# An edge-message kernel: three layers on four cells of the array, a reordered end of the edge loop, and a variance about a centre

## What was changed

The three layers run in cells of 64 (or 32) rows by 64 columns of the array, four matmuls of 256 columns in two banks of PSUM; the input features are laid out for it. A fourth-layer matmul is left out where a group has no edges. In the last groups, one add to the nodes stands ahead of the one-hots, both halves of the fourth layer ahead of the strip sums, and five of nine polynomial parts of tile `early` ahead of the last add, the others behind it. The back maps of tile `early - 1` move behind the last linear map, and the last tile uses banks and buffers of its own, its products with `x` ahead of its wait. Each tile's outputs are now copied and squared in parts by ScalarE, with sums taken in the same instructions; the squares of the scalars are about a centre (the mean of tile 0), so the pass over all nodes behind the loop, VectorE's `add_up`, and the first of two folds are gone. The table for the square root is loaded behind the last linear map.

```diff
-        rbf_slots = keep("rbf", [P, 4 * P])
-        rbf = [rbf_slots[32 * s:32 * (s + 1), :] for s in range(SLOTS)]
+        rbf_slots = keep("rbf", [P, 2, 2 * P])
+        rbf = [rbf_slots[C * (s % 2):C * (s % 2 + 1), s // 2, :] for s in range(SLOTS)]
...
+        layers_ps = ps("layers_ps", [P, 2, 4 * P])
+        hid_ps, tile_ps = layers_ps[:, :, 0:2 * P], layers_ps[:, :, 2 * P:4 * P]
...
-                rows = slice(32 * u, 32 * (u + 1))
-                nc.tensor.matmul(hid_ps[:, :], w_m1[rows, :], rbf[u],
-                                 start=True, stop=True).then_inc(mm1, 1)
+                for r in range(2):
+                    rows = slice(C * (u % 2) + 32 * r, C * (u % 2) + 32 * (r + 1))
+                    nc.tensor.matmul(hid_ps[:, r, :], w_m1[rows, :], rbf[u][32 * r:32 * (r + 1), :],
+                                     start=True, stop=True).then_inc(mm1, 1)
+
+            def in_cells(weights, done):
+
+                clear(pe, cells_cleared)
+                for q in range(2):
+                    for h in range(2):
+                        rows = slice(h * C, (h + 1) * C)
+                        nc.tensor.matmul(hid_ps[q * C:(q + 1) * C, h, :], weights[rows, rows],
+                                         hid[rows, q * 2 * P:(q + 1) * 2 * P], start=True, stop=True).then_inc(done, 1)
...
+                    if k is not None and u == 0:
+                        at_least(pe, node.o_squared, k)
+                    if k is not None and u == 1:
+                        pe.wait_ge(node.sq_done, k + 1)
                     layer1(ni, nu)
...
                     layer4(g, u, 0)
+                    if not ahead:
+                        layer4(g, u, 1)
                 if ahead:
                     layer2(ni, nu)
...
                 if ahead:
                     layer3(ni, nu)
-                if here:
+                if here and ahead:
                     layer4(g, u, 1)
+                if k is not None and u in (0, SLOTS - 1) and ahead:
+                    pe.wait_ge(act3, g + 2)
+                if k is not None and u == 0:
+                    pe.wait_ge(added, g - 1)
+                    node.linear(pe, k, 0, tile_ps)
+                if k is not None and u == SLOTS - 1 and ahead:
+                    node.back(pe, k, 0, tile_ps)
                 if not (static and not 1 <= g <= G):
                     sum_strips(g - 1, (u - 1) % 2, 1)
...
                 pe.wait_ge(added, G)
-                node.linear(pe, sz.early + 1, 0, late_ps[sz.early + 1])
+                node.linear(pe, sz.early + 1, 2, late_ps[sz.early + 1])
+                node.back(pe, sz.early - 1, 0, tile_ps)
                 node.back(pe, sz.early, 1, late_ps[sz.early])
-                node.back(pe, sz.early + 1, 0, late_ps[sz.early + 1])
+                node.back_apart(pe, sz.early + 1, 2, *last_ps)
...
+                if k is not None and u == 0:
+                    node.take(act, k, 0, tile_ps, k)
+                if k is not None and u == SLOTS - 1 and not (static and g == G - 1):
+                    node.give(act, k, 0, tile_ps)
                 if not (static and not 1 <= g <= G):
                     copy_strips(g - 1, (u - 1) % 2)
...
-                node.take(act, sz.early + 1, 0, late_ps[sz.early + 1], sz.early)
+                node.take(act, sz.early + 1, 2, late_ps[sz.early + 1], sz.early)
+
+                nc.scalar.activation(node.unused[:, :], eps_col[:, 0:1], ACT.Sqrt)
+                node.give(act, sz.early - 1, 0, tile_ps)
                 node.give(act, sz.early, 1, late_ps[sz.early])
-                node.give(act, sz.early + 1, 0, late_ps[sz.early + 1])
+                node.give_apart(act, sz.early + 1, 2, *last_ps)
...
-                if not (static and g < 2):
+                if not (static and (g < 2 or g == G - 1)):
                     add_nodes(g - 2)
                 if static and g == G:
-                    for part in range(9):
+                    for part in range(5):
                         node.contract(dve, sz.early, 1, acc, part)
...
+                    if static and g == G - 2:
+                        add_nodes(g - 1)
                     make_shift(g, u)
-                if k is not None and u == 0 and not (static and k == 0):
-                    node.add_up(dve, k - 1)
...
-                node.add_up(dve, sz.early - 1)
+                for part in range(5, 9):
+                    node.contract(dve, sz.early, 1, acc, part)
                 for part in range(9):
-                    node.contract(dve, sz.early + 1, 0, acc, part)
-                for k in range(sz.early, sz.tiles):
-                    node.add_up(dve, k)
+                    node.contract(dve, sz.early + 1, 2, acc, part)
...
+    def back_apart(self, pe, k, s, bank0, bank1):
+
+        nc, here, b = self.nc, self.x[:, bass.ds(k, 1), :, :], self.b[s]
+        nc.tensor.matmul(bank1, self.w_self[:, 1, :], here[:, 0, 1:4, :], start=True, stop=False)
+        nc.tensor.matmul(bank0, self.w_self[:, 0, :], here[:, 0, 0, :], start=True, stop=False)
+        pe.wait_ge(self.b_done, 2 * k + 1)
+        nc.tensor.matmul(bank1, self.w_back[:, 1, :], b[:, 1:4, :], start=False, stop=True).then_inc(self.o_vectors, 1)
+        pe.wait_ge(self.b_done, 2 * k + 2)
+        nc.tensor.matmul(bank0, self.w_back[:, 0, :], b[:, 0, :], start=False, stop=True).then_inc(self.o_done, 1)
...
     def give(self, act, k, s, bank):
-        nc = self.nc
+        nc, out = self.nc, self.outputs(k)
...
         act.wait_ge(self.o_done, k + 1)
-        nc.scalar.activation(self.outputs(k), bank[:, :, :].rearrange("p (b e) n -> p b (e n)", b=2),
-                             ACT.Copy).then_inc(self.o_out, 1)
-        nc.scalar.activation(self.a_sq[s][:, :, :], bank[:, 1:4, :], ACT.Square,
-                             accum_out=self.o1_squares[:, bass.ds(k, 1)]).then_inc(self.o_squared, 1)
...
+        nc.scalar.activation(out[:, 0, 0:P], bank[:, 0, 0:P], ACT.Copy, accum_out=self.moments[:, 0, bass.ds(k, 1)])
+        nc.scalar.activation(out[:, 0, P:2 * P], bank[:, 0, P:2 * P], ACT.Copy)
+        nc.scalar.activation(out[:, 1, :], bank[:, 1, :], ACT.Copy)
+        nc.scalar.activation(bank[:, 0, P:2 * P], bank[:, 0, P:2 * P], ACT.Square,
+                             accum_out=self.moments[:, 2, bass.ds(k, 1)])
+        nc.scalar.activation(bank[:, 1, :], bank[:, 1, :], ACT.Square,
+                             accum_out=self.moments[:, 3, bass.ds(k, 1)]).then_inc(self.o_out, 1)
...
+        self.squares(act, k, s, scalars, bank[:, 0, 0:P]).then_inc(self.o_squared, 1)
...
-            nc.scalar.activation(unused[:, :], eps_col[:, 0:1], ACT.Sqrt)
-            act.wait_ge(mean_done, 1)
-            nc.scalar.activation(squares[:, 0:whole * P].rearrange("p (t n) -> p t n", n=P), o[:, 0, 0:whole, 0, :],
-                                 ACT.Square, bias=mean[:, 1:2], accum_out=total[:, 1:2]).then_inc(squares_done, 1)
```

More of the change, by code:

```diff
@@ L416, in build @@
         path = Path(misfit, misfit_made, patterns, copied, up_out, sz)
-        node = NodeWork(nc, top, sz, x, sums, parts)
+        node = NodeWork(nc, top, sz, x, sums, parts, fold_halves)
         any_pool = edges_any(nc, block, path, sz, up_dram, sums_dram, dst_pt, dst_rows, load_edges, idx, sh, rbf,
@@ L422, in build @@
         edges_near(nc, block, path, sz, up_dram, hand_in, load_edges, idx, sh, rbf, loaded, parts, lane_row, rel, strip_at,
-                   base_i, sums, node)
+                   base_i, sums, eps_col, node)
         block.gpsimd(any_pool)
@@ L428, in edges_near @@
 def edges_near(nc, block, path, sz, up_dram, hand_in, load_edges, idx, sh, rbf, loaded, parts, lane_row, rel, strip_at, base_i,
-               sums, node):
+               sums, eps_col, node):
     G = sz.groups
@@ L649, in step @@
                     node.linear(pe, sz.early, 1, late_ps[sz.early])
+                if static and k == 0 and u == SLOTS - 1:
+                    node.centre_fold(pe, tile_ps)
             with path.fast(pe):
@@ L738, in products @@
                         dve.wait_ge(by_hand[s], 16 * hand_rows[s] * (m + 1))
-                dve.wait_ge(mm4, BANKS * g + b + 1)
+                dve.wait_ge(mm4, BANKS * g + sum(tiles_of(g, q) > 0 for q in range(b + 1)))
                 nc.vector.tensor_tensor(prod[u % 2][:, t, 0::7, :], tpw_ps[b][:, 0:n, 0::3, :],
@@ L933, in layer1 @@
                 at_least(pe, act2, g)
-                rows = slice(32 * u, 32 * (u + 1))
-                nc.tensor.matmul(hid_ps[u % 2][:, :], w_m1[rows, :], rbf[u],
-                                 start=True, stop=True).then_inc(mm1, 1)
+                for r in range(2):
+                    at_least(pe, mm1, 2 * g + r)
+                    rows = slice(C * (u % 2) + 32 * r, C * (u % 2) + 32 * (r + 1))
+                    nc.tensor.matmul(hid_ps[u % 2][:, 2 * P * r:2 * P * (r + 1)], w_m1[rows, :],
+                                     rbf[u][32 * r:32 * (r + 1), :], start=True, stop=True).then_inc(mm1, 1)
```

(44 more changed lines are left out.)

155 lines of the change are left out of this document (74 added, 81 removed).

## The program it belongs to

```python
up0 = h0 @ W_up0;  up1 = einsum('ncx,cd->ndx', h1, W_up1)
r = silu(edge_rbf @ M1); r = silu(r @ M2); r = silu(r @ M3)     # 16 -> 64 -> 64 -> 64, per edge
tpw = (r @ M4).reshape(-1, 4, 64)
x0, x1 = up0[src], up1[src]                                      # the gather
m0e = tpw[:,0]*x0*sh0 + tpw[:,3]*(x1 . sh1)/sqrt(3)
m1e = tpw[:,1]*x0*sh1 + tpw[:,2]*x1*sh0
msg0, msg1 = segment_sum(m0e, dst), segment_sum(m1e, dst)
A0, A1 = msg0 @ W_lin0, msg1 @ W_lin1;  vv = sum(A1*A1, -1)
B0, B1 = polynomials of A0, vv (times A1)
o0, o1 = B0 @ WB0 + h0 @ Wsc0, B1 @ WB1 + h1 @ Wsc1
n0 = (o0 - mean(o0, nodes)) * rsqrt(var(o0, nodes) + eps) * gamma0 + beta0
n1 = o1 * rsqrt(mean(|o1|^2 / 3, nodes) + eps) * gamma1
out = layernorm(x + concat(n0, n1))
```

## Baseline

| | |
|---|---|
| profiled execution | 2069.38 us, span 2067.6 us |
| TensorE matmuls | 1855.1 us busy (90%) |
| VectorE | 1484.7 us busy (72%) |
| ScalarE | 531.3 us busy (26%) |
| GpSimd | 1474.2 us busy (71%), 504.2 us idle ahead of its gathers, 492.1 of them "issue" |
| chain that ended last | GpSimd 50%, issue 20%, TensorE 14%, VectorE 8%, DMA 4%, ScalarE 1% |
| last gather on GpSimd | starts at 1978.35 us |
| first scaled output of the last stage | 2017.12 us |

### One profiled run, no edit

How to read it: one execution, slowest core, us unless ns; L and a number is a source line. 1 busy time by engine, 2 the same in 40 slices (tenths; PEclk the granted TensorE clock), 3 DMA queues, 4 the chain that set the end, 5 groups by cost and what they waited for, 6 DMA issues and landing times.

```text
span 2067.6 us, 57538 instructions
## 1 busy us (share of the span) xinstructions
PE 1855.1 (90%) x18585; PEld 1028.6 (50%) x18585; DVE 1484.7 (72%) x3614; ACT 531.3 (26%) x1019; POOL 1474.2 (71%) x1556
## 2 busy tenths in 40 slices
PE   5989889898988989898889999999999999999974
PEld 5444444444444545444445555555555555545544
DVE  4666667667766767666767787777787787778757
ACT  3222222222221212222222222222222222222226
POOL 3777777777777777777777777777777777777720
PEclk8899999999999999999999999999999999999998
DMA  8444444444444444444444444444444444444413
GB/s 318 114 116 118 116 117 117 118 116 118 116 117 117 117 118 116 117 118 116 116 118 115 117 117 116 119 118 116 118 118 116 117 117 116 119 117 116 116 35 128
DMA packets 132037, 248.27 MB, mean 120 GB/s; under 512 B 58864, under 2 KB 73856, under 8 KB 131680
## 3 DMA queue, kind: packets, MB, share of 16 engines
q0 software_dynamic: 74256, 202.87, 34.3%
q1 hardware_dynamic: 50816, 34.46, 5.8%
q10 hardware_dynamic: 6608, 6.55, 0.9%
HBM read 230.64 MB, written 13.11 MB: 118 GB/s over the span
## 4 chain that ended last, share of the span: by engine, by line
POOL 50%; issue 20%; PE 14%; DVE 8%; DMA 4%; ACT 1%; DVEq 1%; POOLq 0%; ACTq 0%; SPq 0%
POOL near_X L540 50%; DVE near_prod L744 4%; DMA near_X<-up_rows,edges 4%; PE near_tpw_ps L580 3%; PE near_sum_ps L604 2%; PE near_hid_ps L567 2%; PE near_sum_ps L601 2%; PE near_hid_ps L562 1%; PE near_hid_ps L557 1%; DVE near_prod L740 1%; PE near_sum_ps L615 1%; PE near_tile_ps L1309 1%; DVEq L750 0%; DMA x<-x_cm_dram 0%; ACTq L309 0%
## 5 line engine op out<-in xcount | busy, mean ns | idle before, releaser
L540 POOL DMA_INDIRECT near_X<-up_rows,edges x1547 | 1462.5, 945 | 504.2 <-issue 492.1
L744 DVE TENSOR_TENSOR near_prod<-near_tpw_ps,near_X 128x384 f32<-128x384 f32 x1564 | 789.6, 546 | 0.0
L740 DVE TENSOR_TENSOR near_prod<-near_tpw_ps,near_X 128x256 f32<-128x256 f32 x782 | 325.5, 416 | 456.4 <-DMA near_X<-up_rows,edges 327.8
L670 ACT ACTIVATE near_hid<-near_hid_ps 128x512 f32<-128x512 f32 x588 | 351.1, 597 | 1059.5 <-PE near_hid_ps L567 484.5
L580 PE MATMUL near_tpw_ps<-table,near_hid 64*128 64x256 f32 x3136 | 463.4, 412 | 0.9 <-DVE near_prod L744 0.8
L580 PEld LDWEIGHTS near_tpw_ps<-table,near_hid 64*128 64x128 f32 x3136 | 280.8, 191 | 198.2 <-issue 114.8
L601 PE MATMUL near_sum_ps<-near_prod,near_hot 128*24 128x256 f32 x3130 | 252.4, 394 | 114.5 <-DVE sums L754 114.5
L604 PE MATMUL near_sum_ps<-near_prod,near_hot 128*24 128x128 f32 x9378 | 339.5, 277 | 0.0
L604 PEld LDWEIGHTS near_sum_ps<-near_prod,near_hot 128*24 128x24 f32 x9378 | 278.8, 105 | 71.2 <-issue 4.3
L557 PE MATMUL near_hid_ps<-rbf,table 32*128 32x512 f32 x392 | 224.7, 653 | 44.2 <-issue 43.4
L567 PE MATMUL near_hid_ps<-near_hid,table 128*128 128x512 f32 x392 | 233.2, 678 | 1.4 <-ACT near_hid L670 1.4
(11 more groups left out here) (149 smaller groups left out, 683.3 us busy)
## 6 DMA issues: line engine op xcount, KB each, us to landing
near_X<-up_rows SPq DMA_DIRECT2D x2048, 1.0 KB
near_X<-up_rows,edges POOLq DMA_INDIRECT x1547
rbf<-rbf_in_dram SPq DMA_DIRECT2D x196, 64.0 KB
x<-x_cm_dram SPq DMA_DIRECT2D x12, 512.0 KB, 13.7
up_rows<-up_sb ACTq DMA_DIRECT2D x12, 512.0 KB, 9.9
out_dram<-fin_y SPq DMA_DIRECT2D x12, 512.0 KB, 2.9
edges<-edges_in_dram SPq DMA_DIRECT2D x196, 20.0 KB
table<-table_dram SPq DMA_DIRECT2D x1, 998.0 KB, 9.4
```

The costliest lines, as they stand in the source:

```text
L540: pool.indirect_dma_start(out=X[u][:, t, :], out_offset=None, in_=up_dram[:, :], in_offset=bass.IndirectOffsetOnAxis(ap=idx[u][:, t:t + 1] ...
L670: nc.scalar.activation(out[:, :], hid_ps[:, :], ACT.Silu).then_inc((act1, act2, act3)[layer], 1)
L740: nc.vector.tensor_tensor(prod[u % 2][:, t, 0::7, :], tpw_ps[b][:, 0:n, 0::3, :], X[u][:, from_t, 0:C].unsqueeze(2).to_broadcast([P, n, 2, ...
L744: done = nc.vector.tensor_tensor(prod[u % 2][:, t, 1 + 3 * v:4 + 3 * v, :], tpw_ps[b][:, 0:n, 1 + v:2 + v, :].to_broadcast([P, n, 3, C]), ...
```

## A guess before measuring

GpSimd's gathers were taken to bound the loop, so the gain lay behind it: 6.9 us (last add) - 1.5 (ScalarE's outputs) + 3.9 (statistics) = 9.3 us, giving 2062.1 us, range 2058.5 to 2067.

## Measured

The edit saved 0.6% of the run time.

The changed kernel took 2059.09 us (median of 4 runs, 2058.33 to 2059.22), the kernel before 2071.44 us in the same runs: a ratio of 0.994, 95% interval 0.9928 to 0.9953. The profiled executions differ by 10.6 us (spans of 2067.6 and 2057.0 us).

A forecast was written before the change was run, and what follows sets the result against it.

The forecast's parts named there:

- the loop gains 0: Edge loop: GpSimd's 1547 gathers of 945 ns set the pace, so gain 0 and the last gather at the same instant.
- TensorE's time lies beside the gathers and counts for nothing: Edge loop: four-cell layers shorten the 678 ns matmuls, but that time lies beside the gathers.
- the last add to the nodes comes 6.9 us sooner: Behind the last gather: reordered work moves the last add from 1999.57 to about 1992.7, 6.9 us.
- the add that was moved ahead of the one-hots: Last group but one: the add gating its strip sums, at 1984.83 behind the one-hots, comes 1.4 us sooner.
- ScalarE becomes the limit: Behind the last add: table load and three tiles' outputs on ScalarE end near 2004.8, not 2010.2.
- its longer outputs give 1.5 us back: ScalarE's outputs, six or seven passes each instead of two: 1.5 of the 6.9 us are given back.
- the price of a tile's outputs: ScalarE behind the loop: about 2.3 us a tile, by the 0.60 us eviction.
- the statistics give 3.9 us: Behind the outputs: table load (1.3 us), the 2.84 us pass over all squares and its small tail leave the chain, 3.9 us.
- The sum: Whole kernel: 6.9 - 1.5 + 3.9 = 9.3 us gained, first scaling from 2017.12 to about 2007.8.
- the figure: Whole kernel: predicted time 2062.1 us; faster by over 0.2% given 0.85.
- The other side: Edge loop: cells don't run together, 465 us of matmuls double, TensorE passes GpSimd's pace, near 2400 us; slower: 0.06.

## Review

### Why the prediction was right, and where its terms were off

The main cause of the 12.35 us is the order of work behind the last gather, and after it the statistics. With the order put back the kernel took 2067.72 us (8.6 us more), with the statistics put back 2061.27 us (2.2 us more, with overlapping intervals), with both put back, the cells kept, 2071.37 us against 2071.79 us of the kernel before. In the profiled executions the stage from the last gather to the first scaled output took 38.77 us before and 27.27 us after; with the order put back it grew by 5.9 us, with the statistics by 4.6 us, of which 3.5 us lie behind the last add to the nodes and 1.1 us go with a lower clock of TensorE ahead of it, and with both by 12.0 us. Parts of these differences are not the edits' own, as is said below.

**Forecast: the loop gains 0, since GpSimd's gathers set its pace. Right.** GpSimd issued its 1547 gathers at 946 ns with the old gaps, and the last one started at 1978.88 instead of 1978.35 us, though TensorE's matmuls fell by 172 us. With the layers on the whole array again and without the waits that the cells had brought, the kernel still gained 13.1 us (2062.78 against 2075.86, on another chip). The cells did overlap as forecast. The Trainium skill, TensorE: Matmul & The Clock Gate, in its part on packing small matmuls, says that matmuls in different parts of the array run at the same time and take together little more than one. The trace agrees that they overlap: a layer in four cells took 0.66 us where the whole array took 1.13.

**Forecast: TensorE's time lies beside the gathers and counts for nothing. Too simple.** Less of it brought nothing, but TensorE has little room for more. The cells share two banks with the node work, which brings waits of TensorE for ScalarE. With the layers on the whole array and these waits and places kept, the kernel took 2086.81 us: gathers slipped to 75 in 100 us instead of 80, and the last one started at 1995.89 us. So the cells bring no time by themselves; they make room for the waits that come with them.

**Forecast: the last add to the nodes comes 6.9 us sooner. It came 5.6 us sooner (1993.96 instead of 1999.57 us).** Of the miss, 0.8 us lie at the add that was moved ahead of the one-hots, put at 1.4 us sooner, and 0.5 us behind it. That add came at 1984.21 instead of 1984.83 us, only 0.6 us sooner. The last gather was half a microsecond later, and VectorE met a late fourth layer. TensorE had stood idle for 3.45 us and then ran at a granted clock of 0.62 of full speed (1976.60 to 1981.10 us), as its timeline in the changed kernel shows:

```profile
1976.61 0.63 PE L622 MATMUL near_sum_ps<-near_prod,near_hot 128*24 128x256 f32 x8 [3.45 <-DVE sums L789]
...
1978.25 1.13 PE L578 MATMUL near_layers_ps<-near_hid,table 64*64 64x256 f32 x8
...
1979.31 1.82 PE L601 MATMUL near_tpw_ps<-table,near_hid 64*128 64x256 f32 x8
...
1981.17 0.42 DVE L775 TENSOR_TENSOR near_prod<-near_tpw_ps,near_X 128x256 f32<-128x256 f32 x1 [0.21 <-PE near_tpw_ps L601]
```

The same layer takes 0.66 us and the fourth 1.14 us at other places of this timeline.

What the prediction left out is the clock behind this add. In the kernel before, the strip sums waited 2.35 us for it and then ran at half clock (granted 0.50, the level of 1.2 GHz); in the changed kernel they follow the fourth layer without a wait, at full clock (1.00, 2.4 GHz; they start at 1984.95 us and take 0.63 us instead of 1.07). The kernel before, its row and its window (the granted clock is the third number from the end), and the window of the changed kernel:

```profile
1985.31 1.07 PE L601 MATMUL near_sum_ps<-near_prod,near_hot 128*24 128x256 f32 x8 [2.35 <-DVE sums L754]
...
1985.30:1987.60 2.30, 2.29 (x34) 1.48 (x34) 1.38 (x4) 0.00 (x0) 0.00 (x0) 0.50 0.04 7
...
1984.90:1987.20 2.30, 2.30 (x65) 1.73 (x64) 2.27 (x6) 0.00 (x0) 0.00 (x0) 1.00 0.03 7
```

With order and statistics put back and the cells kept, this clock stayed at 1.00, and a fourth-layer step behind it took 0.70 us (two instructions, the matmuls of missing edges left out) instead of 1.56 us (eight): there the last add came 1.9 us sooner behind the last gather than in the kernel before. So not all of the 5.6 us need be the order's. With the order alone put back, the stage from the last gather to the last add was 19.5 us, 4.4 us more than in the changed kernel.

**Forecast: ScalarE becomes the limit, and its longer outputs give 1.5 us back. Wrong in size and sign.** That ScalarE becomes the limit is right: without the early table load the stage from the last add to the first scaling was 11.56 instead of 12.19 us. But the price of a tile's outputs was put at 2.3 us, from one eviction of 0.60 us; it is 1.68 us (1998.91 to 2000.59), as parts of 128 and 256 columns overlap. The outputs ended 6.28 us sooner than before, 0.67 us more than the add brought. The Trainium skill, ScalarE: Activation LUTs, in the section on what a table load costs, gives about 1283 ns for the load; the trace has 1.28 us.

**Forecast: the statistics give 3.9 us. They gave 4.7 us.** From the outputs' end to the first scaling it was 6.97 us and is 2.28 us. The forecast's own terms, a table load of 1.3 us and the pass with its tail, 3.35 us (2011.58 to 2014.93 us), come to 4.65 us already; it wrote 3.9 without saying what takes the rest. In the kernel before the last fold starts behind the tail:

```profile
2014.93 0.59 PE L1456 MATMUL fin_stat_ps<-fin_total,fold_halves 128*128 128x3 f32 x2 [4.06 <-ACT fin_squares L1484]
```

The pass is gone as said. The stretch ahead of it, with the table load and the first fold, was 1.43 us, and 0.34 us are left of it. Behind the last fold, which started at 2014.93 us and now starts at 2004.21 us, 0.25 us more are saved. Put back, the statistics cost only 3.5 us between the last add and the first scaling, since without the early table load and the squares about a centre the outputs end 1.2 us sooner (8.70 us behind the last add instead of 9.91).

**The sum was 9.3 us; it is 10.97 us at the first scaling, 10.6 us in the spans, 12.35 us by the medians.** The misses partly cancel: 1.3 us too much for the add, 2.2 and 0.8 us too little for the outputs and the statistics. The medians hold more than the two profiled executions because the kernel before happened to be profiled at 2069.38 us, under its median. The time of 2059.09 us lies 3.0 us under the figure, and only 0.6 us inside the range: that it held owes something to luck.

**The other side**, cells that don't run together and TensorE past GpSimd's pace, did not come. TensorE past the pace was nearer than its small chance suggests: whole-array layers with the waits kept did this, at 2086.81 us.

### What to carry to other kernels

Where one engine sets the pace of a loop to its last instruction, look for the gain behind that instruction: ask of each engine's order there what stands ahead of the one operation that the end waits for. Relieving an engine that doesn't set the pace brought no time here, but loading it can cost. Before a change shares banks or adds waits, count what is left of that engine: with TensorE 94 to 97% busy in the loop, 28 us hung on a few waits and places. And where a stage holds a wait of TensorE, read the granted clock behind it too, since the matmuls there can take almost twice as long.

### What the runs showed of the hardware

With the layers in cells TensorE had less work and a lower clock. The mean granted clock of the execution was 0.963 before, 0.918 after, 0.907 to 0.922 in all kernels with cells, 0.954 to 0.959 with whole-array layers and the waits kept, and 0.965 with whole-array layers and without those waits. No run tells the smaller amount of work from the shape of the matmuls. The lower level shows in matmuls that the change did not touch: the fourth layer took 412 ns each before and 430 ns after, 413 ns with the layers on the whole array and the waits removed. A part of the saved time is spent on this; it costs nothing here, in the loop.

Behind the last gather the clock falls after some idle stretches of TensorE and not after others of about the same length. The strip sums took 1.07 us at a granted clock of 0.51 after an idle of 1.00 us with the statistics put back (1989.30 to 1991.70 us), and 0.63 us at 1.00 after one of 1.52 us with the order put back (1991.00 to 1993.00 us). The stage from the last gather to the last add took 16.1 to 16.2 us in the three kernels with the new order and the slow strip sums (statistics back, layers and waits back, no early load), and 15.1 us in the changed kernel: about 1.1 us of such a stage goes with the clock.

A gather's length has two levels, 946 and 949 ns in the median, from one execution to another. They are worth 5 us in the start of the last gather (1978.9 against 1983.8; two executions with a median of 949 ns lie between, at 1982.4 and 1982.9). That they are part of why one kernel's times spread by that much is likely and not shown, as only one execution of each kernel was profiled.

A table load at 1997.51 us did not spare the next one at 2003.89 us for the same function, with only copies and squares between them. The two uses stand in different parts of the program, the first inside a branch. The Trainium skill, ScalarE activation tables: per-element evaluation and per-set limits, in the section on table sets in the compiler and the runtime, says that the back end places the loads block by block. The second load fits that; no run moved the first use into the later part to show it.
